# The last stage: VectorE weighs four experts in one instruction and TensorE adds them in PSUM, in batches of 4, 8, 8, 6, 4, 2 images

## The chip, the cores and the metric

The kernel runs on one core of a Trainium2 chip. The metric is the device time of one call in microseconds (us), the median over runs. An engine is named as the profile names it: PE is TensorE (PEld its weight loads), DVE is VectorE, ACT is ScalarE, POOL is GpSimd, SP is SyncE.

## The reference

A window attention over 32 images of 32x32 tokens with 128 features, then a layer over all 32,768 tokens in which a graph attention (524,288 edges and a self loop for each token) gives each token 16 values (four heads by four experts), from which the two experts of each token and their weights follow. Every expert is computed for every token, and the two chosen are added up by weight. The last part is what the change touches:

```python
agg = jax.ops.segment_sum(msg, dst, num_segments=M).reshape(M, HEADS * NUM_EXPERTS) + b_gat
scores = _layernorm(agg, ln_gamma, ln_beta).reshape(M, HEADS, NUM_EXPERTS).mean(1)
scores = scores.reshape(Bc, Nc, NUM_EXPERTS)
topk_s, topk_i = jax.lax.top_k(scores, TOP_K)
w = jax.nn.softmax(topk_s, axis=-1)
out = jnp.zeros_like(x)
for ei in range(NUM_EXPERTS):
    g = jnp.where(topk_i == ei, w, 0.0).sum(-1)
    hh = jax.nn.gelu(x @ W1[ei] + b1[ei], approximate=False)
    out = out + g[..., None] * (hh @ W2[ei] + b2[ei])
```

To this sum the kernel adds the attention's output `x2_rows`, the residual. M is 32,768, TOP_K is 2, NUM_EXPERTS and HEADS are 4.

## The kernel before

Three stages run one after another. `attention` fills the first 1,976 us of the profiled span. `edges` takes until about 10,820 us: 64 chunks, in each of which POOL gathers 68 x 128 rows of neighbours (L1602), VectorE builds one-hot operands (L1418, L1419) for a histogram on TensorE (L1651), and TensorE computes the experts of 512 tokens: eight products of 128x512 f32 into `hbank` (L1658), a gelu on ScalarE after each (L1627), and the second layer into `ybank` (L1667), which VectorE reads (L1431). It leaves in DRAM the sums of the graph attention by sorted edge, `state_rows` (24 values a row), and the four experts' outputs of each token, `expert_out`. `combine` is the last stage, and the only one that the change touches.

`combine` works on 32 images. An image is 8 tiles (`TILES`) of 128 tokens, and the four experts' outputs of an image are 128 partitions x 4,096 f32 (`ye`, 2,048 KB), its residual 128 x 1,024 (`xr`, 512 KB). Images are grouped in batches by `SIZES`, here four of eight. The engines' programs are written out by hand, each in order, with semaphores between them:

- POOL (L1793) gathers for each tile of a batch the 128 rows of `state_rows` into `srow`, which has two buffers, taken by turns of batches. So from the third batch on it first waits (`s_read`, L1790) until VectorE has read that buffer, by the third instruction of an earlier batch's `gates` (L1823). The 192 gathers of the first three batches are not held by a batch that is being weighed: the third waits only for the start of the first batch's gates.
- VectorE runs `gates(k)` (L1819 to L1861), a chain of 55 instructions over all tiles of the batch in which nearly each waits for the one before (`link`, by `s_step`): the mean of messages, layer norm with a square root by four Newton steps, the scores, the rank of each expert by comparing all six pairs (L1850 to L1852, with `beat` as the outcome of a comparison), and the weights `gate`, for which ScalarE takes an exponential (L1780).
- ScalarE then multiplies two or three of an image's four experts in place by their weights (`weigh`, L1773), one activation of 128x128 for each tile and expert, 16 or 24 an image.
- VectorE multiplies and adds the other one or two (L1878, eight instructions of 128x128 an expert) onto the residual, and adds ScalarE's two or three (L1885, one instruction of 128x1024 an expert).
- SP loads images into six buffers (`BUFS`, L1749, L1750) ahead of their use, stores each finished image (L1757), and then loads the image six later into the buffer that was freed.

TensorE does nothing in this stage. A batch's images begin when its gates are done; the next batch's gates begin when VectorE has finished the last image.

Of the kernel before, what the change touches and what calls it, by code (L numbers as in the profile page):

```python
# [25 lines left out]
P = 128  # L26
BANK = 512
# [1658 lines left out]
def combine(nc, state_rows, ix, expert_out, x2_rows, b_gat, gamma, beta, out):  # L1686
# [4 lines left out]
    SIZES = (8, 8, 8, 8)  # L1691
# [5 lines left out]

    def by_vector(m):

        return 2 - m % 2  # L1700

    with ExitStack() as ctx:
# [20 lines left out]
        beat = sb("beat", [P, BT])  # L1723
# [12 lines left out]
        s_scaled = sem("s_scaled")  # L1736
        s_res = sem("s_res")
# [25 lines left out]
        @block.scalar  # L1763
        def _(act):
            def weigh(k, m):
                b = m % BUFS

                act.wait_ge(s_ye[b], 16 * (m // BUFS) + 16)
                for x in range(by_vector(m), EXPERTS):
                    for t in range(TILES):  # L1770
                        part = ye[b][:, t, x * P:(x + 1) * P]
                        g = (m - FIRST[k]) * TILES + t
                        last = act.activation(part, part, ACT.Copy, scale=gate[:, g, x:x + 1])  # L1773
                last.then_inc(s_scaled, 1)

            for k in range(BATCHES):
                tiles = SIZES[k] * TILES

                act.wait_ge(s_lo, k + 1)
                act.activation(gate[:, 0:tiles, :], gate[:, 0:tiles, :], ACT.Exp).then_inc(s_ex, 1)  # L1780
                act.wait_ge(s_gate, k + 1)
                for m in range(FIRST[k], FIRST[k] + SIZES[k]):
                    weigh(k, m)

        @block.gpsimd
        def _(pool):
            for k in range(BATCHES):
# [9 lines left out]
        def _(dve):  # L1797
# [8 lines left out]
            def gates(k):  # L1806
# [41 lines left out]
                for u in range(EXPERTS):  # L1848
                    for v in range(u + 1, EXPERTS):
                        link(dve.tensor_tensor(beat[:, 0:N], sc[:, 0:N, u], sc[:, 0:N, v], ALU.is_ge))  # L1850
                        dve.tensor_tensor(rank[:, 0:N, v], rank[:, 0:N, v], beat[:, 0:N], ALU.add)  # L1851
                        link(dve.scalar_tensor_tensor(out=rank[:, 0:N, u], in0=rank[:, 0:N, u], scalar=1.0, in1=beat[:, 0:N],  # L1852
                                                      op0=ALU.add, op1=ALU.subtract))
# [9 lines left out]

            for k in range(BATCHES):
                gates(k)
                for m in range(FIRST[k], FIRST[k] + SIZES[k]):
                    b = m % BUFS
                    dve.wait_ge(s_ye[b], 16 * (m // BUFS) + 16)
                    dve.wait_ge(s_xr[b], 16 * (m // BUFS) + 16)
                    if m >= BUFS:  # L1870

                        dve.wait_ge(s_st[b], 16 * (m // BUFS))
                    tile0 = (m - FIRST[k]) * TILES
                    for x in range(EXPERTS):
                        if x < by_vector(m):
                            for t in range(TILES):
                                before = xr[b][:, t, :] if x == 0 else res[b][:, t, :]
                                last = dve.scalar_tensor_tensor(out=res[b][:, t, :], in0=ye[b][:, t, x * P:(x + 1) * P],  # L1878
                                                                scalar=gate[:, tile0 + t, x:x + 1], in1=before,
                                                                op0=ALU.mult, op1=ALU.add)  # L1880
                        else:
                            if x == by_vector(m):

                                dve.wait_ge(s_scaled, m + 1)
                            last = dve.tensor_tensor(res[b][:, :, :], res[b][:, :, :], ye[b][:, :, x * P:(x + 1) * P], ALU.add)  # L1885
# [46 lines left out]
```

## Time and profile before

| what | value |
|---|---|
| time, median of 3 runs | 11302.15 us (11301.26 to 11305.25) |
| the profiled execution | 11406.52 us |
| its span | 11404.8 us |
| `combine` in the span | from 10824 us, some 580 us |
| granted TensorE clock, mean of the span | 0.63 of full speed |
| busy, of the span | PE 37%, PEld 20%, DVE 47%, ACT 19%, POOL 43% |

The profile is of one execution. A row of a timeline gives the start in us from the span's start, the duration, engine, line of the kernel, operation, the tiles written and read with their shapes, the count of instructions that the row joins, and in brackets how long the engine stood idle before it and what ended that. "issue" there means that the engine waited for nothing that the profile shows, "remote" for something that it cannot name. The shares of the whole span say little on `combine`, which is 5% of it; the stage is read by itself.

### The profile page before, as it was taken

The numbers are of one execution on the slowest core, as the hardware profiler recorded it, in microseconds if no ns is written. First come the engines' busy times: TensorE is split into PE (matmuls) and PEld (weight loads), VectorE is DVE, ScalarE is ACT, GpSimd is POOL, SyncE is SP. The second block draws the span as 40 slices with busy tenths as digits, with TensorE's granted clock in tenths as the row PEclk, the third lists the DMA queues.
The fourth block names the chain that finished last, engine by engine and source line by source line (L and its number), as shares of the span: only waits on it lengthen the run. The fifth ranks groups of instructions, "written<-read, shape, count | busy, mean of one in ns | idle before, by whom it ended". The sixth has DMA issues, their size and how long they took to land. (4 is left out here: it accounts for less than half of the span.)

```text
span 11404.8 us, 104675 instructions
## 1 busy us (share of the span) xinstructions
PE 4230.9 (37%) x31385; PEld 2300.7 (20%) x31448; DVE 5397.3 (47%) x14623; ACT 2169.7 (19%) x4631; POOL 4862.3 (43%) x5600
## 2 busy tenths in 40 slices
PE   6899987223222222222222223322222222222300
PEld 4666665011111111111111111111111111111100
DVE  9999998233333333333333333333333333333437
ACT  5777775000000000000000000000000000000015
POOL 3222221644444444444444444444444444444261
PEclk8999998555555555555555555555555555555555
DMA  1222222000001110100000000000110100010147
GB/s 51 59 59 59 59 59 64 16 22 22 22 22 25 27 22 22 22 22 22 22 22 22 22 22 22 22 22 22 29 23 22 22 22 22 22 22 22 32 136 220
DMA packets 503856, 419.15 MB, mean 37 GB/s; under 512 B 160546, under 2 KB 400338, under 8 KB 502866
## 3 DMA queue, kind: packets, MB, share of 16 engines
q1 hardware_dynamic: 355842, 356.89, 9.9%
q0 software_dynamic: 147552, 56.96, 4.3%
q8 instruction: 186, 3.05, 0.1%
q14 instruction: 276, 2.26, 0.1%
HBM read 203.44 MB, written 176.45 MB: 33 GB/s over the span
## 5 line engine op out<-in xcount | busy, mean ns | idle before, releaser
L1602 POOL DMA_INDIRECT edge_G<-node_rows,edge_src x4352 | 4113.1, 945 | 4601.1 <-DVEq L1359 3293.7
L1651 PE MATMUL edge_cbank<-edge_ohh,edge_ohl 128*128 128x256 bf16 x4096 | 1481.1, 396 | 6159.5 <-DVE edge_ohh L1419 5207.8
L1419 DVE TENSOR_SCALAR edge_ohh<-edge_iob,edge_dlf 128x256 bf16<-128x256 bf16 x4096 | 1220.1, 300 | 2169.1 <-issue 2168.9
L1418 DVE TENSOR_SCALAR edge_ohl<-edge_iob,edge_dlf 128x128 bf16<-128x128 bf16 x4096 | 1107.5, 271 | 2159.5 <-issue 2114.5
L1651 PEld LDWEIGHTS edge_cbank<-edge_ohh,edge_ohl 128*128 128x128 bf16 x4096 | 434.4, 106 | 7199.7 <-DVE edge_ohh L1419 5948.5
L1627 ACT ACTIVATE edge_hid<-edge_hbank,edge_b1c 128x512 f32<-128x512 f32 x512 | 351.7, 687 | 7228.5 <-PE edge_hbank L1658 7199.7
L1431 DVE TENSOR_TENSOR edge_yo<-edge_ybank,edge_b2r 128x512 f32<-128x512 f32 x256 | 177.0, 692 | 1003.5 <-PE edge_ybank L1667 940.1
L569 POOL TENSOR_TENSOR attn_nw<-attn_st 128x8 f32<-128x8 f32 x64 | 42.4, 662 | 1409.6 <-DVE attn_st L1024 1409.6
L1658 PE MATMUL edge_hbank<-edge_xt,edge_w 128*128 128x512 f32 x1024 | 601.4, 738 | 29.2 <-ACT edge_hid L1627 16.3
L1667 PE MATMUL edge_ybank<-edge_w,edge_hid 128*128 128x128 f32 x4096 | 477.7, 278 | 76.3 <-ACT edge_hid L1627 62.0
L1667 PEld LDWEIGHTS edge_ybank<-edge_w,edge_hid 128*128 128x128 f32 x4096 | 465.7, 193 | 130.0 <-issue 100.6
L1035 DVE TENSOR_TENSOR attn_keys<-attn_keys 128x1024 f32<-128x1024 f32 (+1 forms) x340 | 477.2, 1404 | 8.7 <-DVE attn_keys L1040 0.5
L1040 DVE TENSOR_TENSOR attn_keys<-attn_keys 128x1024 f32<-128x1024 f32 (+1 forms) x340 | 475.9, 1400 | 0.1
L1125 DVE TENSOR_REDUCE attn_mx<-attn_score 128x16 f32<-128x1024 f32 (+1 forms) x272 | 314.5, 1156 | 86.3 <-PE attn_score L892 52.8
L892 PE MATMUL attn_score<-attn_km,attn_qT 64*64 64x256 f32 x4096 | 293.5, 400 | 86.5 <-DVE attn_S L1127 77.4
L1127 DVE TENSOR_TENSOR attn_S<-attn_score,attn_mx 128x1024 f32<-128x1024 f32 (+1 forms) x272 | 316.0, 1162 | 9.3
L1793 POOL DMA_INDIRECT comb_srow<-state_rows,end_index x256 | 248.1, 969 | 130.8 <-issue 77.4
L926 PE MATMUL attn_out<-attn_vx,attn_pT 128*64 128x34 f32 x8192 | 297.5, 228 | 14.0 <-DVE attn_att L1114 14.0
L911 PE MATMUL attn_turn<-attn_ident,attn_S 128*128 128x128 f32 x2048 | 292.4, 286 | 0.8 <-ACT attn_pT L758 0.8
L758 ACT ACTIVATE attn_pT<-attn_turn 128x1024 f32<-128x1024 f32 (+1 forms) x272 | 268.0, 985 | 130.1 <-PE attn_turn L911 128.0
L751 ACT ACTIVATE attn_S<-attn_S 128x1024 f32<-128x1024 f32 (+1 forms) x272 | 276.9, 1018 | 29.1 <-DVE attn_S L1127 27.4
L1658 PEld LDWEIGHTS edge_hbank<-edge_xt,edge_w 128*128 128x128 f32 x1024 | 205.6, 232 | 378.0 <-ACT edge_hid L1627 272.3
(268 smaller groups left out, 6001.4 us busy)
## 6 DMA issues: line engine op xcount, KB each, us to landing
edge_G<-node_rows,edge_src POOLq DMA_INDIRECT x4352
expert_out<-edge_yo SPq DMA_DIRECT2D x64, 1024.0 KB
comb_ye<-expert_out SPq DMA_DIRECT2D x32, 2048.0 KB
state_rows<-edge_O SPq DMA_DIRECT2D x64, 816.0 KB, 3.6
attn_km<-attn_kT SPq DMA_DIRECT2D x1024, 32.0 KB, 2.0
attn_xin<-in_x SPq DMA_DIRECT2D x32, 512.0 KB, 4.4
attn_xres<-in_x SPq DMA_DIRECT2D x32, 512.0 KB, 5.4
x_rows<-attn_x SPq DMA_DIRECT2D x32, 512.0 KB, 3.4
```

The lines of the kernel that those rows point to most:

```text
L926: last = pe.matmul(out_bank[e * WTOK:(e + 1) * WTOK, j % OUT_SLOTS, c:c + VW], pT[j % 2][:, st, g, e * WTOK:(e + 1) * WTOK], vx[st][:, 2 * ...
L1035: return dve.tensor_tensor(out, a, b, ALU.min)
L1040: return dve.tensor_tensor(out, a, b, ALU.max)
L1125: dve.tensor_reduce(top, scores, AX_X, ALU.max).then_inc(s_mx, 1)
L1127: dve.tensor_tensor(S[j % RING_S][:, :, lo:hi, :, :].rearrange("p a s h k -> p a (s h) k"), scores, top.unsqueeze(3).to_broadcast([P, 2, ( ...
L1418: dve.tensor_scalar(ohl[:, t % RING, :], iob[:, 0:P], dlf[:, 0, t:t + 1], None, ALU.is_equal)
L1419: dve.tensor_scalar(ohh[:, t % RING, :], iob[:, :], dlf[:, 1, t:t + 1], None, ALU.is_equal).then_inc(s_oh, 1)
L1602: pool.indirect_dma_start(G[b][:, t, :], None, node_rows, bass.IndirectOffsetOnAxis(ap=src[b][:, t:t + 1], axis=0)).then_inc(s_g[b][2 * t ...
L1627: act.activation(hid[:, k, :], hbank[k % 2][:, :], ACT.Gelu, bias=b1c[:, k:k + 1]).then_inc(s_ge, 1)
L1651: pe.matmul(cbank[b][:, 0:HI], ohl[:, t % RING, :], ohh[:, t % RING, :], start=(t == 0), stop=(t == HC - 1)).then_inc(s_ohp, 1)
L1658: pe.matmul(hbank[k % 2][:, :], w1[:, k // HB, (k % HB) * P:(k % HB + 1) * P], xt[b][:, :], start=True, stop=True).then_inc(s_l1, 1)
L1667: last = pe.matmul(ybank[t % 2][:, x * P:(x + 1) * P], hid[:, x * HB + h, t * P:(t + 1) * P], w2[:, x, h, :], start=(h == 0), stop=(h == H ...
```

## The change

Four things change in `combine`, nothing elsewhere.

The batches are 4, 8, 8, 6, 4 and 2 images. An image's four experts are weighed by VectorE in one in-place multiplication of 128x4096 (`weigh`, new L1876) with the weights broadcast over the features. TensorE adds the four up: for each half of the tiles four products of 128x512 f32 with the identity matrix as the stationary operand, accumulated in PSUM (`total`, two buffers, new L1782). VectorE then adds that sum to the residual (`result`, new L1886). Within a batch VectorE's order is weigh(m), result(m-1), weigh(m+1), and so on. ScalarE keeps only the exponential. POOL builds the identity ahead of its first gather. In `gates` the ranks are found by distance: for d = 1, 2, 3 all pairs of experts that are d apart in one comparison, then one addition and one combined step, nine instructions for eighteen.

```diff
-    SIZES = (8, 8, 8, 8)
+    SIZES = (4, 8, 8, 6, 4, 2)
...
+        ident = sb("ident", [P, P])
+        total = [ctx.enter_context(nc.psum_tensor(f"comb_total{i}", [P, TILES * P], F32)) for i in range(2)]
...
-                for m in range(FIRST[k], FIRST[k] + SIZES[k]):
-                    weigh(k, m)
+
+        @block.tensor
+        def _(pe):
+            pe.wait_ge(s_ident, 2)
+            for m in range(IMAGES):
+                b = m % BUFS
+                if m >= 2:
+
+                    pe.wait_ge(s_res, m - 1)
+                pe.wait_ge(s_scaled, m + 1)
+                for h in range(2):
+                    for x in range(EXPERTS):
+                        last = pe.matmul(total[m % 2][:, h * BANK:(h + 1) * BANK], ident[:, :],
+                                         ye[b][:, h * TILES // 2:(h + 1) * TILES // 2, x * P:(x + 1) * P],
+                                         start=x == 0, stop=x == EXPERTS - 1)
+                last.then_inc(s_total, 1)
...
-                for u in range(EXPERTS):
-                    for v in range(u + 1, EXPERTS):
-                        link(dve.tensor_tensor(beat[:, 0:N], sc[:, 0:N, u], sc[:, 0:N, v], ALU.is_ge))
...
+                for d in range(1, EXPERTS):
+
+                    won = beat[:, 0:N, 0:EXPERTS - d]
+                    link(dve.tensor_tensor(won, sc[:, 0:N, 0:EXPERTS - d], sc[:, 0:N, d:EXPERTS], ALU.is_ge))
+                    link(dve.tensor_tensor(rank[:, 0:N, d:EXPERTS], rank[:, 0:N, d:EXPERTS], won, ALU.add))
...
+            def weigh(k, m):
+                b = m % BUFS
+                dve.wait_ge(s_ye[b], 16 * (m // BUFS) + 16)
+                at = (m - FIRST[k]) * TILES
+                parts = ye[b][:, :, :].rearrange("p t (x d) -> p t x d", d=P)
+                dve.tensor_tensor(parts, parts, gate[:, at:at + TILES, :].unsqueeze(3).to_broadcast([P, TILES, EXPERTS, P]),
+                                  ALU.mult).then_inc(s_scaled, 1)
+
+            def result(m):
...
+                dve.wait_ge(s_total, m + 1)
+                dve.tensor_tensor(res[b][:, :, :], total[m % 2][:, :].rearrange("p (t d) -> p t d", d=P), xr[b][:, :, :],
+                                  ALU.add).then_inc(s_res, 1)
...
-                    b = m % BUFS
-                    dve.wait_ge(s_ye[b], 16 * (m // BUFS) + 16)
...
+                    weigh(k, m)
+                    if m > FIRST[k]:
+                        result(m - 1)
+                result(m)
```

Three places show how this stands on the engines. On TensorE, at the end of its program, what the difference of the two kernels shows (a row "x256" joins equal instructions; `comb_total` is the accumulator in PSUM):

```order
 L1683 MATMUL edge_cbank<-edge_ident,edge_total 128x20
 L1179 UNCONDITIONAL_BRANCH
+L1771 UNCONDITIONAL_BRANCH
+L1782 MATMUL comb_total<-comb_ye,comb_ident 128x512 x256
+L1698 UNCONDITIONAL_BRANCH
```

TensorE, which ended with `edges`, now has 256 products, eight for each of 32 images.

On VectorE, in the first batch's gates before, from the maximum of the scores on, the first two of six pairs:

```order
L1847 TENSOR_REDUCE comb_mx<-comb_sc 128x64
L1850 TENSOR_TENSOR comb_beat<-comb_sc 128x64 [waits comb_s_step]
L1851 TENSOR_TENSOR comb_rank<-comb_rank,comb_beat 128x64 [waits comb_s_step]
L1852 SCALAR_TENSOR_TENSOR comb_rank<-comb_rank,comb_beat 128x64
L1850 TENSOR_TENSOR comb_beat<-comb_sc 128x64 [waits comb_s_step]
L1851 TENSOR_TENSOR comb_rank<-comb_rank,comb_beat 128x64 [waits comb_s_step]
L1852 SCALAR_TENSOR_TENSOR comb_rank<-comb_rank,comb_beat 128x64
```

And now, with 32 tiles in the first batch, the whole of the ranks (`comb_beat` holds up to three comparisons):

```order
L1853 TENSOR_REDUCE comb_mx<-comb_sc 128x32
L1857 TENSOR_TENSOR comb_beat<-comb_sc 128x96 [waits comb_s_step]
L1858 TENSOR_TENSOR comb_rank<-comb_rank,comb_beat 128x32x3 [waits comb_s_step]
L1859 SCALAR_TENSOR_TENSOR comb_rank<-comb_rank,comb_beat 128x32x3 [waits comb_s_step]
L1857 TENSOR_TENSOR comb_beat<-comb_sc 128x32x2 [waits comb_s_step]
L1858 TENSOR_TENSOR comb_rank<-comb_rank,comb_beat 128x32x2 [waits comb_s_step]
L1859 SCALAR_TENSOR_TENSOR comb_rank<-comb_rank,comb_beat 128x32x2 [waits comb_s_step]
L1857 TENSOR_TENSOR comb_beat<-comb_sc 128x32 [waits comb_s_step]
L1858 TENSOR_TENSOR comb_rank<-comb_rank,comb_beat 128x32 [waits comb_s_step]
L1859 SCALAR_TENSOR_TENSOR comb_rank<-comb_rank,comb_beat 128x32 [waits comb_s_step]
```

The 18 instructions over 64 elements have become nine over up to 96, each of which waits for the one before.

On VectorE, before, the last instruction of the first gates and the first two images and a half:

```order
L1861 TENSOR_TENSOR comb_gate<-comb_gate,comb_mx 128x256 [waits comb_s_step]
L1878 SCALAR_TENSOR_TENSOR comb_res<-comb_ye,comb_gate,comb_xr 128x128 [waits comb_s_step,comb_s_xr0,comb_s_ye0]
L1878 SCALAR_TENSOR_TENSOR comb_res<-comb_ye,comb_gate,comb_xr 128x128 x7
L1878 SCALAR_TENSOR_TENSOR comb_res<-comb_ye,comb_gate,comb_res 128x128 [waits comb_s_step]
L1878 SCALAR_TENSOR_TENSOR comb_res<-comb_ye,comb_gate,comb_res 128x128 x7
L1885 TENSOR_TENSOR comb_res<-comb_res,comb_ye 128x1024 [waits comb_s_scaled,comb_s_step]
L1885 TENSOR_TENSOR comb_res<-comb_res,comb_ye 128x1024 [waits comb_s_step]
L1878 SCALAR_TENSOR_TENSOR comb_res<-comb_ye,comb_gate,comb_xr 128x128 [waits comb_s_xr1,comb_s_ye1]
L1878 SCALAR_TENSOR_TENSOR comb_res<-comb_ye,comb_gate,comb_xr 128x128 x7
L1885 TENSOR_TENSOR comb_res<-comb_res,comb_ye 128x1024 [waits comb_s_scaled,comb_s_step]
```

And now, the same place, with all four images of the first batch:

```order
L1868 TENSOR_TENSOR comb_gate<-comb_gate,comb_mx 128x128 [waits comb_s_step]
L1876 TENSOR_TENSOR comb_ye<-comb_ye,comb_gate 128x4096 [waits comb_s_step,comb_s_ye0]
L1876 TENSOR_TENSOR comb_ye<-comb_ye,comb_gate 128x4096 [waits comb_s_ye1]
L1886 TENSOR_TENSOR comb_res<-comb_total,comb_xr 128x1024 [waits comb_s_total,comb_s_xr0]
L1876 TENSOR_TENSOR comb_ye<-comb_ye,comb_gate 128x4096 [waits comb_s_ye2]
L1886 TENSOR_TENSOR comb_res<-comb_total,comb_xr 128x1024 [waits comb_s_total,comb_s_xr1]
L1876 TENSOR_TENSOR comb_ye<-comb_ye,comb_gate 128x4096 [waits comb_s_ye3]
L1886 TENSOR_TENSOR comb_res<-comb_total,comb_xr 128x1024 [waits comb_s_total,comb_s_xr2]
L1886 TENSOR_TENSOR comb_res<-comb_total,comb_xr 128x1024 [waits comb_s_total,comb_s_xr3]
```

The 11 or 18 instructions an image, with a wait on ScalarE's `comb_s_scaled`, have become two, with the wait on TensorE's `comb_s_total` behind the next image's weighing.

## Rows read from the trace of the kernel before

**Rows 1.** Windows: stretch, length; busy (instructions) PE PEld DVE ACT POOL; PEclk, DMA, GB/s.

```profile
10906.00:10962.70 56.70, 0.00 (x0) 0.00 (x0) 26.13 (x54) 0.42 (x1) 43.29 (x45) 0.50 0.08 10
10962.70:11108.40 145.70, 0.00 (x0) 0.00 (x0) 50.23 (x116) 56.34 (x160) 80.56 (x83) 0.50 0.48 139
...
11137.20:11236.50 99.30, 0.00 (x0) 0.00 (x0) 50.45 (x117) 51.48 (x160) 43.26 (x45) 0.50 0.60 182
11236.50:11264.70 28.20, 0.00 (x0) 0.00 (x0) 25.88 (x54) 0.42 (x1) 0.00 (x0) 0.50 0.87 273
11264.70:11318.80 54.10, 0.00 (x0) 0.00 (x0) 50.39 (x118) 46.83 (x160) 0.00 (x0) 0.50 0.87 275
...
11347.00:11405.00 58.00, 0.00 (x0) 0.00 (x0) 50.15 (x116) 46.81 (x160) 0.00 (x0) 0.50 0.58 184
```

**Rows 2.** Timeline, POOL: first gathers, 64th, first of the last batch, last.

```profile
10824.60 0.97 POOL L1793 DMA_INDIRECT comb_srow<-state_rows,end_index  x1 [9.51 <-PEq L1702]
...
10903.27 0.94 POOL L1793 DMA_INDIRECT comb_srow<-state_rows,end_index  x1 [0.30 <-issue]
...
11112.11 1.86 POOL L1793 DMA_INDIRECT comb_srow<-state_rows,end_index  x1 [43.86 <-DVEq L1823]
...
11193.01 0.94 POOL L1793 DMA_INDIRECT comb_srow<-state_rows,end_index  x1 [0.30 <-issue]
```

**Rows 3.** Timeline, VectorE: start of the first gates, rank steps there, and in the second.

```profile
10905.66 0.29 DVE L1819 TENSOR_SCALAR comb_l<-comb_srow 128x256 f32<-128x256 f32 x1 [91.85 <-DMA comb_srow<-state_rows,end_index]
...
10929.05 0.27 DVE L1850 TENSOR_TENSOR comb_beat<-comb_sc 128x64 f32<-128x64 f32 x1 [2.17 <-issue]
...
10933.24 0.30 DVE L1850 TENSOR_TENSOR comb_beat<-comb_sc 128x64 f32<-128x64 f32 x1 [2.35 <-remote]
...
11129.20 0.27 DVE L1850 TENSOR_TENSOR comb_beat<-comb_sc 128x64 f32<-128x64 f32 x1
...
11129.98 0.27 DVE L1850 TENSOR_TENSOR comb_beat<-comb_sc 128x64 f32<-128x64 f32 x1
```

**Rows 4.** Timeline, ScalarE's weighing in the first, second and third batch.

```profile
10971.72 0.40 ACT L1773 ACTIVATE comb_ye<-comb_ye,comb_gate 128x128 f32<-128x128 f32 x1 [1.01 <-issue]
...
11202.11 0.40 ACT L1773 ACTIVATE comb_ye<-comb_ye,comb_gate 128x128 f32<-128x128 f32 x1 [0.31 <-issue]
...
11264.72 2.44 ACT L1773 ACTIVATE comb_ye<-comb_ye,comb_gate 128x128 f32<-128x128 f32 x8 [2.05 <-DVEq L1862]
```

**Rows 5.** The page, costliest groups: busy us, mean ns, idle before and its releaser.

```profile
L1419 DVE TENSOR_SCALAR edge_ohh<-edge_iob,edge_dlf 128x256 bf16<-128x256 bf16 x4096 | 1220.1, 300 | 2169.1 <-issue 2168.9
```

**Rows 6.** Timeline, ScalarE's gelus in `edges`: first chunk, and one of the twenties.

```profile
2131.70 0.69 ACT L1627 ACTIVATE edge_hid<-edge_hbank,edge_b1c 128x512 f32<-128x512 f32 x1 [4.92 <-remote]
...
5193.84 0.69 ACT L1627 ACTIVATE edge_hid<-edge_hbank,edge_b1c 128x512 f32<-128x512 f32 x1 [0.17 <-PE edge_hbank L1658]
```

**Rows 7.** Timeline, first chunks of `edges`: POOL's last gather, VectorE's first reading.

```profile
2151.67 0.94 POOL L1602 DMA_INDIRECT edge_G<-node_rows,edge_src  x1 [0.30 <-issue]
...
2173.80 1.29 DVE L1431 TENSOR_TENSOR edge_yo<-edge_ybank,edge_b2r 128x512 f32<-128x512 f32 x2 [63.39 <-remote]
```

**Rows 8.** The page, costliest groups: the expert products of `edges`.

```profile
L1658 PE MATMUL edge_hbank<-edge_xt,edge_w 128*128 128x512 f32 x1024 | 601.4, 738 | 29.2 <-ACT edge_hid L1627 16.3
...
L1658 PEld LDWEIGHTS edge_hbank<-edge_xt,edge_w 128*128 128x128 f32 x1024 | 205.6, 232 | 378.0 <-ACT edge_hid L1627 272.3
```

**Rows 9.** Durations of two VectorE lines, min/median/max in ns.

```profile
L1885 DVE TENSOR_TENSOR comb_res<-comb_res,comb_ye x80: 1224/1225/1227, 10985.7 to 11399.5; 128x1024 f32<-128x1024 f32 x80
...
L1397 DVE TENSOR_TENSOR edge_msg<-edge_G,edge_wbank x64: 2792/2794/2796, 2189.3 to 10797.6; 128x1088 f32<-128x1088 f32 x64
```

**Rows 10.** Windows and one gelu in a later chunk of `edges`; PEclk is third from the end.

```profile
5189.00:5191.00 2.00, 2.00 (x3) 0.73 (x3) 0.00 (x0) 0.69 (x1) 0.00 (x0) 0.50 0.00 0
5193.00:5198.00 5.00, 4.61 (x10) 1.19 (x8) 0.00 (x0) 3.77 (x6) 0.00 (x0) 1.00 0.00 0
...
5191.57 0.69 ACT L1627 ACTIVATE edge_hid<-edge_hbank,edge_b1c 128x512 f32<-128x512 f32 x1 [1.02 <-PE edge_hbank L1658]
```

More of the change, by code:

```diff
@@ L1722, in combine @@
         sc = sb("sc", [P, BT, EXPERTS])
-        beat = sb("beat", [P, BT])
+        beat = sb("beat", [P, BT, EXPERTS - 1])
+        ident = sb("ident", [P, P])
+        total = [ctx.enter_context(nc.psum_tensor(f"comb_total{i}", [P, TILES * P], F32)) for i in range(2)]
         rank = sb("rank", [P, BT, EXPERTS])
@@ L1736, in combine @@
         s_scaled = sem("s_scaled")
+        s_ident = sem("s_ident")
+        s_total = sem("s_total")
         s_res = sem("s_res")
@@ L1764, in _ @@
         def _(act):
-            def weigh(k, m):
-                b = m % BUFS
[L1768 to L1774, printed above, removed]
             for k in range(BATCHES):
@@ L1780, in _ @@
                 act.activation(gate[:, 0:tiles, :], gate[:, 0:tiles, :], ACT.Exp).then_inc(s_ex, 1)
-                act.wait_ge(s_gate, k + 1)
-                for m in range(FIRST[k], FIRST[k] + SIZES[k]):
-                    weigh(k, m)
+        @block.tensor
[12 more added lines that the diff above has]
+                last.then_inc(s_total, 1)
         @block.gpsimd
         def _(pool):
+            pool.memset(ident[:, :], 0.0).then_inc(s_ident, 1)
+            pool.wait_ge(s_ident, 1)
+            pool.affine_select(out=ident[:, :], in_=ident[:, :], compare_op=ALU.not_equal, fill=1.0,
+                               base=0, pattern=[[-1, P]], channel_multiplier=1).then_inc(s_ident, 1)
             for k in range(BATCHES):
@@ L1847, in gates @@
                 link(dve.tensor_reduce(mx[:, 0:N], sc[:, 0:N, :], AX_X, ALU.max))
-                for u in range(EXPERTS):
-                    for v in range(u + 1, EXPERTS):
-                        link(dve.tensor_tensor(beat[:, 0:N], sc[:, 0:N, u], sc[:, 0:N, v], ALU.is_ge))
-                        dve.tensor_tensor(rank[:, 0:N, v], rank[:, 0:N, v], beat[:, 0:N], ALU.add)
-                        link(dve.scalar_tensor_tensor(out=rank[:, 0:N, u], in0=rank[:, 0:N, u], scalar=1.0, in1=beat[:, 0:N],
-                                                      op0=ALU.add, op1=ALU.subtract))
+                for d in range(1, EXPERTS):
+                    won = beat[:, 0:N, 0:EXPERTS - d]
+                    link(dve.tensor_tensor(won, sc[:, 0:N, 0:EXPERTS - d], sc[:, 0:N, d:EXPERTS], ALU.is_ge))
+                    link(dve.tensor_tensor(rank[:, 0:N, d:EXPERTS], rank[:, 0:N, d:EXPERTS], won, ALU.add))
+                    link(dve.scalar_tensor_tensor(out=rank[:, 0:N, 0:EXPERTS - d], in0=rank[:, 0:N, 0:EXPERTS - d], scalar=1.0, in1=won,
+                                                  op0=ALU.add, op1=ALU.subtract))
                 link(dve.tensor_scalar(rank[:, 0:N, :], rank[:, 0:N, :], 2.0, None, ALU.is_lt))
@@ L1866, in _ @@
                 for m in range(FIRST[k], FIRST[k] + SIZES[k]):
-                    b = m % BUFS
-                    dve.wait_ge(s_ye[b], 16 * (m // BUFS) + 16)
[L1869 to L1885, printed above, removed]
-                        if x < EXPERTS - 1:
-                            link(last)
-                    last.then_inc(s_res, 1)
+                    weigh(k, m)
+                    if m > FIRST[k]:
+                        result(m - 1)
+                result(m)
 def window_attention_graph_experts(nc, x, w_qkv, b_qkv, w_o, b_o, w_gat, att_src, att_dst, b_gat,
```

6 lines of the change are left out of this document (4 added, 2 removed).

## The prediction

> **What bounds the kernel now.** I cut the last stage at the points where VectorE's gates end and where its additions end, and read the table of windows [rows 1]. It holds four `gates` (the first 56.7 us, the third 28.2, the others much like the third) and four batches of eight images: 145.7, 99.3, 54.1 and, with the last store, 58.0. The batches contain the same 50 us of VectorE and 47 to 56 us of ScalarE work, yet cost 145.7, 99.3 and 54.1 us; what differs is POOL, which ran 83, 45 and no gathers in them. So the stage has two limits: with no gathers it is bound by VectorE and ScalarE together (54.1/8 = 6.8 us an image), and beside gathers by something else.
>
> The timelines show what. POOL gathers 128 rows every 1.25 us ((10903.27 - 10824.60)/63) [rows 2]. Beside that, ScalarE's 0.40 us activations come 1.40 us apart with 1.01 us of "issue" before each, against eight in 2.44 us later [rows 4]; VectorE's rank steps, three instructions, come every 4.19 us against 0.78 [rows 3]: 1.40 us an instruction on either engine. It does not begin at once: `gates(0)` begins at 10905.66 and is some 30 instructions in when the first long gap stands ahead of 10929.05 [rows 3]. Nor does it stop at once: ScalarE is quick again from 11202.11, 8 us after the last gather ended (11193.01 + 0.94) [rows 2, 4]. I take it to belong to the timed runs too: in `edges` the same gaps ahead of one of two such VectorE lines (L1419) add up to 2169 us of "issue" [rows 5], most of it while POOL gathers; were that the profiler's doing, the median would lie far more than 104 us (0.9%) under the profiled time.
>
> TensorE under gathers is seen once, at the start of `edges`: ScalarE gets one `hbank` every 5.61 us (4.92 idle + 0.69) and every 0.86 us when free (0.17 + 0.69) [rows 6]. One such 128x512 f32 product is two MATMUL and two LDWEIGHTS (1024 of each for 64 chunks x 8 products) [rows 8], so 5.61 is again 1.40 for each of four. After the last gather there (2151.67 + 0.94) the reader of the next products starts only at 2173.80: 21 us [rows 7].
>
> **The change part by part**, on the profiled execution's own clock, whose span ends at 11404.8 (the call took 1.7 us more, and 104 us more than the median; I carry the difference over to the median).
>
> *The first batch is four images.* `gates(0)` waits for 32 gathers, not 64: 32 x 1.25 = 40 us less, and 0.5 us for building `ident` (an estimate: two small POOL instructions). It begins at 10866.2.
>
> *Ranks.* 9 instructions for 18. Free, that is 1.5 us of the 28.2: six groups of 0.78 [rows 3] against three of about 1.05 for their wider operands. Under gathers `gates(0)` cost 28.5 us more than the free one, over its last 25 instructions, 1.14 each; 16 are left, so 18. Wide instructions grow with the batch, nine of 1,024 elements at 1.22 us each of which 1.07 grows, and about half of the remaining 15 us of busy time: 17 us of the 26.7. That makes the gates 26.7, 22.4, 18.1 and 13.8 us for 8, 6, 4 and 2 images. There are now six instead of four: free, 126 us against 113. The first costs 18.1 + 18.2 and ends at 10902.5.
>
> *Weighing.* One 128x4096 instruction. From 1.225 us for 1,024 elements [rows 9], and a fixed part of 0.16, it is 4.4 us; the dearest row, a multiplication with a broadcast operand at 2.79 us for 1,088 [rows 9], makes it 10.5. I take 4.4: the first is the nearer in layout. With `result` at 1.2 us VectorE needs 5.6 us an image. `result(m-1)` waits for TensorE behind `weigh(m)`; behind it stands only `weigh(m+1)`, so TensorE always has one weighed image ahead. ScalarE keeps the six exponentials.
>
> *Adding up on TensorE.* 8 products an image. Free they cost 0.86 us each at a granted clock of 1.00 and 1.71 (1.02 + 0.69) at 0.50 [rows 6, 10], 6.85 or 13.7 us an image. The clock stands at 0.50 in the whole stage before [rows 1]; in `edges` it rose to 1.00 after a few products back to back [rows 10], so I add 2.4 us for each batch that begins cold. A free batch of n images is then 4.4 + 2.4 + 6.85 n + 1.2 us: 62.8 for eight, against 54.1 before. Under gathers an image is 8 x 5.61 = 44.9 us, with the first image of a stretch free, as VectorE's first 30 instructions were. ScalarE before needed only 20 x 1.40 = 28. This is the price on which the forecast rests: the work moves to the engine that issues the most instructions for it, 32 an image, in just the stretch where an instruction costs 1.40 us.
>
> *POOL.* It still issues 256 gathers. A gather that began while VectorE ran a 1.2 us instruction with two SBUF inputs took 1.86 us instead of 0.94 [rows 2]. If a 4.4 us weigh holds one up likewise, each costs POOL up to 3.5 us; I take half, 5 us for the three in the first batch and 3 for the next. The Trainium skill (SBUF — State Buffer, "Who interferes with whom") says that such an instruction contends with a POOL one that reads SBUF, under an exclusive lock, but infers that descriptor generation is not stalled by it; by that inference the 8 us would be none. The row of 1.86 us speaks for some lock.
>
> *SP* issues the same loads and stores; `weigh` needs `ye` as ScalarE did, and six buffers cover it.
>
> *The sum.* The 160 gathers that need no wait end at 10825.1 + 160 x 1.25 + 5 = 11030, completions are late for 21 us more, so TensorE is free at 11051; since 10907 it did 144/44.9 = 3.2 images, and the fourth with the flush. Batch 0 ends at 11052 (before: eight images at 11108.4). `gates(1)` to 11079; the 48 gathers of batch 3 start in it at 11056, as their like did at 11112.11 in the gates before, end at 11119 and weigh on TensorE until 11127. Batch 1: weighed 11083.5, first image 11093, 0.8 image until 11127, the other 6.2 at 6.85, then 1.2: 11171. `gates(2)` to 11198, batch 2 beside 32 gathers until 11223: 11270. `gates(3)` to 11293; the last 16 gathers cost nothing; six images to 11342. `gates(4)` 18.1 and four images 35.4: 11396. `gates(5)` 13.8 and two images 21.7: 11431. Last store 3.9 (58.0 - 54.1) [rows 1]: 11435. That is +30 us, or 11302 + 30 = **11332**. If the lag after each burst is 21 us rather than 8, it is +61 (11363).
>
> **The rivals.**
>
> *R1, TensorE is not held.* If its completions pass beside the gathers, and only VectorE's linked instructions are slow, batch 0 ends at 10902.5 + 35.4 = 10938; `gates(1)` starts with its 96 rows at 10951 and ends slow at 10996, batch 1 at 11059, `gates(2)` (slow again) 11104, batch 2 11167, then 22.4 + 49, 18.1 + 35.4, 13.8 + 21.7 and 3.9: 11331, that is -74 us, 11228: faster. For it: only one of an image's 32 instructions signals anyone. Against it: ScalarE's activations signalled once in 16 or 24 and were slow one by one [rows 4]. It decides from the point where an image costs under some 28 us beside gathers.
>
> *R2, only the first batch is held.* If the bursts of 48 and 32 gathers are too short to delay TensorE, batches 1 and 2 cost 62.8 each, and the end is 11396: -9 us, 11293, no difference.
>
> *R3, TensorE stays at 0.50.* Then 13.7 us an image for the 26 or so free ones: +30 + 26 x 6.85, less the six 2.4s, about +194, 11496. Against it the clock's rise in `edges` at the same kind of product [rows 10].
>
> *R4, weighing costs the dear price.* 10.5 + 1.2 = 11.7 us of VectorE an image against 6.85: some 26 x 4.9 = +127 on top, 11459. For it: one operand is read from a broadcast [rows 9].
>
> **How the numbers follow.** Forecast 0.42, from 11332 to 11363 by the lag. R2 0.15, R1 0.16, R3 and R4 0.09 together. The remaining 0.18 is an instruction price for TensorE between nothing and 1.40 us, which lands between R1 and the forecast: 0.11 within 0.2%, 0.07 faster. A difference under 0.2% (22.6 us) cannot be told from none here. Slower: 0.42 + 0.09 = 0.51. Same 0.15 + 0.11 = 0.26. Faster 0.16 + 0.07 = 0.23. The range goes from R1 (11228) with 6 us under it for a POOL lock that does not exist, to the forecast's upper end with a second lock's cost, 11385; R3 and R4 and half of what is faster than R1 lie outside.
>
> **What would show it.** `gates(0)` begins 40 us earlier and has 9 slow rank steps. Weigh: 4.4 us (R4: 10.5). In the first batch `result` waits on TensorE for about 45 us an image (R1: under 10), and the batch ends some 20 us after the 160th gather rather than at once. Batches 1 and 2 near 92 and 73 us (R2: 63). The granted clock is 1.00 from the second or third product of the free batches (R3: 0.50). The forecast is wrong if the first batch ends before 11000, or if TensorE is not what the second waits for.

## The result and the profile after

The changed kernel takes 11240.54 us (median of 5 runs, 11230.39 to 11250.34) against 11302.15 us: a ratio of 0.9945, interval 0.9931 to 0.9960. It is faster by 62 us. The forecast was 11332 us, slower by 30.

Its profiled execution has a span of 11228.6 us, 176 us less than the one of before, and that number misleads. The first gather of `combine` stands at 10723.43 us in it and at 10824.60 in [rows 2]: 101 of the 176 us lie ahead of the stage, in code that did not change. The experiments below ran on four occasions, on which the kernel before took 11388, 11383, 11407 and 11308 us. So I compare the stage itself, from its first gather to the end of the span: **580.2 us before, 505.2 after, 75 less**. Every time of a stage below is read in this way from one profile, and gates and batches from the starts of VectorE's instructions. The same code can read some us otherwise: e8, e9 and e10 below leave the changed `combine` as it is, behind other `edges`, and its stage reads 501.2, 518.4 and 503.7 us there.

The windows of the changed kernel, cut at its gates and batches, up to the end of batch 2 (columns as in [rows 1]):

```profile
10723.40:10768.20 44.80, 0.00 (x0) 0.00 (x0) 0.00 (x0) 0.00 (x0) 34.09 (x36) 0.50 1.02 320
10768.20:10786.50 18.30, 0.00 (x0) 0.00 (x0) 16.10 (x47) 0.31 (x1) 13.74 (x15) 0.50 0.39 111
10786.50:10821.80 35.30, 29.33 (x64) 12.72 (x64) 22.35 (x8) 0.00 (x0) 30.12 (x18) 0.89 0.60 181
10821.80:10858.40 36.60, 0.00 (x0) 0.00 (x0) 0.00 (x0) 0.00 (x0) 27.56 (x30) 0.54 0.64 186
10858.40:10903.90 45.50, 0.00 (x0) 0.00 (x0) 24.94 (x47) 0.42 (x1) 35.02 (x35) 0.50 0.08 10
10903.90:10974.10 70.20, 60.96 (x128) 26.22 (x128) 44.48 (x16) 0.00 (x0) 59.53 (x36) 0.88 0.75 230
10974.10:11001.30 27.20, 0.00 (x0) 0.00 (x0) 24.93 (x47) 0.42 (x1) 20.80 (x22) 0.52 1.06 331
11001.30:11064.10 62.80, 56.91 (x128) 24.88 (x128) 44.47 (x17) 0.00 (x0) 48.81 (x28) 0.94 0.83 249
```

Beside the forecast's own steps (us), with the experiment e1 that is explained below:

| part | forecast | after | e1 |
|---|---|---|---|
| first gather to `gates(0)` | 42 | 45 | 45 |
| `gates(0)`, batch 0 | 36, 150 | 18, 35 | 18, 154 |
| wait for rows | 0 | 37 | 0 |
| `gates(1)`, batch 1 | 27, 92 | 45, 70 | 27, 89 |
| `gates(2)`, batch 2 | 27, 72 | 27, 63 | 27, 72 |
| the last three gates and batches, store | 165 | 164 | 166 |
| stage | 610 | 505 | 598 |

Batch 0 beside gathers, which the forecast put at 45 us an image, runs at the free price: VectorE's `result` comes every 6.86 us, after short waits for TensorE.

```profile
10799.94 1.23 DVE L1886 TENSOR_TENSOR comb_res<-comb_total,comb_xr 128x1024 f32<-128x1024 f32 x1 [4.65 <-PE comb_total L1782]
10801.08 4.42 DVE L1876 TENSOR_TENSOR comb_ye<-comb_ye,comb_gate 128x4096 f32<-128x4096 f32 x1
10806.80 1.23 DVE L1886 TENSOR_TENSOR comb_res<-comb_total,comb_xr 128x1024 f32<-128x1024 f32 x1 [1.30 <-PE comb_total L1782]
```

What is new stands on POOL. Its timeline at the first two weighs:

```profile
10786.49 0.94 POOL L1799 DMA_INDIRECT comb_srow<-state_rows,end_index  x1 [0.30 <-issue]
10787.74 4.03 POOL L1799 DMA_INDIRECT comb_srow<-state_rows,end_index  x1 [0.31 <-issue]
10792.08 4.03 POOL L1799 DMA_INDIRECT comb_srow<-state_rows,end_index  x1 [0.30 <-issue]
10796.41 0.95 POOL L1799 DMA_INDIRECT comb_srow<-state_rows,end_index  x1 [0.30 <-issue]
```

VectorE's row of these two weighs, joined:

```profile
10786.49 8.80 DVE L1876 TENSOR_TENSOR comb_ye<-comb_ye,comb_gate 128x4096 f32<-128x4096 f32 x2 [0.15 <-issue]
```

And the groups of the stage (busy us, mean ns, idle before; L1799 are the gathers, which took 248.1 us before, 969 ns in the mean):

```profile
L1799 POOL DMA_INDIRECT comb_srow<-state_rows,end_index x256 | 331.7, 1296 | 83.9 <-issue 83.9
...
L1876 DVE TENSOR_TENSOR comb_ye<-comb_ye,comb_gate 128x4096 f32<-128x4096 f32 x32 | 140.9, 4420 | 1.1 <-DVE comb_gate L1868 0.4 <-issue 0.2
```

A gather that begins during a weigh takes 4.03 us or more instead of 0.94, and ends 0.82 us after the weigh does. That is all that is left of the weigh, not half of it, and it happens at 25 of the 26 weighs that begin before the last gather: with a few shorter delays, 331.7 - 248.1 = 84 us more POOL time. Once the weighs come every 6.9 us, POOL does about three gathers in that time, one each 2.3 us instead of 1.25; over the whole of batch 1 it is one each 2.0 us.

Theories, then. **P**: the slow stretch (1.40 us an instruction on VectorE, ScalarE and TensorE) needs gathers in dense succession; a weigh holds POOL, thins them out and so ends the slow stretch. **T**, the forecast's R1: TensorE is never held. **L**: the slow stretch comes only where the loads of images do not run (`gates(1)` above are slow with the DMA engines at 0.08, `gates(2)` are not with the engines at 1.06).

### The profile page after: what moved, and what is told of

Its sections match the earlier page's. It is cut to its first block and busy times, and to the rows that moved or that the text cites. A ratio compares the mean times of both kernels' runs of the same rounds, so it can differ in the third digit from the quotient of the medians.

```text
span 11228.6 us, 104782 instructions
## 1 busy us (share of the span) xinstructions
PE 4436.4 (40%) x31960; PEld 2386.5 (21%) x31960; DVE 5368.5 (48%) x14279; ACT 1971.2 (18%) x3993; POOL 4964.2 (44%) x5602
## 5 line engine op out<-in xcount | busy, mean ns | idle before, releaser
L1658 PE MATMUL edge_hbank<-edge_xt,edge_w 128*128 128x512 f32 x1024 | 565.9, 697 | 28.3 <-issue 19.1
L1799 POOL DMA_INDIRECT comb_srow<-state_rows,end_index x256 | 331.7, 1296 | 83.9 <-issue 83.9
L1782 PE MATMUL comb_total<-comb_ye,comb_ident 128*128 128x512 f32 x512 | 235.6, 623 | 279.5 <-DVE comb_ye L1876 246.4
```

The costliest lines, as they stand in the source:

```text
L1658: pe.matmul(hbank[k % 2][:, :], w1[:, k // HB, (k % HB) * P:(k % HB + 1) * P], xt[b][:, :], start=True, stop=True).then_inc(s_l1, 1)
L1782: last = pe.matmul(total[m % 2][:, h * BANK:(h + 1) * BANK], ident[:, :], ye[b][:, h * TILES // 2:(h + 1) * TILES // 2, x * P:(x + 1) * P] ...
L1799: pool.indirect_dma_start(srow[k % 2][:, t, :], None, state_rows, bass.IndirectOffsetOnAxis(ap=ix[:, at:at + 1], axis=0)).then_inc(s_rows[ ...
```

## The hold taken away: e1

```diff
+pgate = ctx.enter_context(nc.psum_tensor("comb_pgate", [P, BT, EXPERTS], F32))
...
-link(dve.tensor_tensor(gate[:, 0:N, :], gate[:, 0:N, :], by_token(mx[:, 0:N], EXPERTS), ALU.mult))
+link(dve.tensor_tensor(pgate[:, 0:N, :], gate[:, 0:N, :], by_token(mx[:, 0:N], EXPERTS), ALU.mult))
...
-dve.tensor_tensor(parts, parts, gate[:, at:at + TILES, :].unsqueeze(3).to_broadcast([P, TILES, EXPERTS, P]),
+dve.tensor_tensor(parts, parts, pgate[:, at:at + TILES, :].unsqueeze(3).to_broadcast([P, TILES, EXPERTS, P]),
```

> The changed kernel, but the last step of the gates writes the weights into PSUM and weigh reads them there, so that weigh has one SBUF operand. Theory P (a weigh holds POOL's gather for its 4 us, which paces the gathers and so keeps the 1.40 us an instruction away): the gathers under a weigh go back from 4.03 to 0.95 us, the slow stretch comes back, TensorE needs up to 45 us an image in batch 1 and the stage grows from 505 us to 520 to 560. Theory L (the slow stretch sets in only where no loads of images run): nothing of that, the gathers end some 80 us earlier, gates(1) starts up to 12 us earlier, the stage is 490 to 500 us. Theory T (TensorE is never held): like L.

The time is 11407.97 us, 1.0013 (1.0004 to 1.0023) of the kernel before, and the stage 597.8 us. A weigh costs the same (4412 ns), its gathers do not notice it, and TensorE's sums come 44.8 us apart. First POOL beside the first weigh, then VectorE in batch 0:

```profile
10883.86 0.94 POOL L1800 DMA_INDIRECT comb_srow<-state_rows,end_index  x1 [0.30 <-issue]
10885.11 0.94 POOL L1800 DMA_INDIRECT comb_srow<-state_rows,end_index  x1 [0.30 <-issue]
...
10904.69 1.22 DVE L1887 TENSOR_TENSOR comb_res<-comb_total,comb_xr 128x1024 f32<-128x1024 f32 x1 [13.32 <-issue]
...
10949.49 1.22 DVE L1887 TENSOR_TENSOR comb_res<-comb_total,comb_xr 128x1024 f32<-128x1024 f32 x1 [39.25 <-remote]
...
10994.28 1.23 DVE L1887 TENSOR_TENSOR comb_res<-comb_total,comb_xr 128x1024 f32<-128x1024 f32 x1 [39.24 <-remote]
```

T falls: TensorE is held, at 44.8 us an image where the forecast had 44.9. The two kernels, at 505 and 598 us, differ only in where the weights lie, and with it in whether a weigh holds a gather. That reading weights from PSUM should itself slow TensorE is ruled out by e7 below, where they lie there too and batch 0 takes 35.4 us. The last column of the table above is e1: but for `gates(0)` it is the forecast.

## The same without a weigh: e2, e5, e11, e16

The kernel before, with POOL slowed by an instruction of its own (an iota over N columns into a tile that nothing reads) after each gather from the second batch on; in e16 one long one after every 16th. N is 1024 in e2, 256 in e5, 64 in e11 and 4096 in e16.

```diff
 pool.indirect_dma_start(srow[k % 2][:, t, :], None, state_rows,
                         bass.IndirectOffsetOnAxis(ap=ix[:, at:at + 1], axis=0)).then_inc(s_rows[k % 2], 16)
+if k > 0:
+    pool.iota(idle[:, :], pattern=[[1, N]], base=0, channel_multiplier=0).then_inc(s_idle, 1)
+    paced[0] += 1
+    pool.wait_ge(s_idle, paced[0])
```

> The kernel before, but POOL does a 128x1024 iota of its own after each gather from the second batch on, so that a gather comes every 2.3 us or so instead of 1.25. Theory P: ScalarE's activations in the first batch come 0.3 us apart instead of 1.40, rank steps of the first gates 0.8 us a pair instead of 4.2, and the first batch takes 55 to 70 us instead of 146. Theory L: activations stay 1.40 us apart while gathers run without loads.

> The kernel before (weighing by ScalarE and VectorE, four batches of eight) with a 128x256 iota after each gather from the second batch on: about 1.5 us a gather instead of 1.25. Theory P, if a pause of 0.25 us in 1.5 is enough: no slow stretch, batches of 54 us, each batch then waits for its rows (64 x 1.5 = 96 us a batch against 82 of work), and the stage takes 450 to 470 us against 580 before and 505 after. If such a pause is too short: gates(0) 57 us and the first batch over 120 us, the stage 590 us or more. What the change does on TensorE would then be worth nothing by itself in the first case.

> The kernel before with a 128x64 iota after each gather of combine from the second batch on (e5 had 128x256): if still no slow stretch, batches of 54 us and a shorter wait for rows, the stage 450 to 480 us against 506 in e5; if the pause is too short now, gates(0) 57 us, the first batch over 120 us and the stage over 570.

> The kernel before with one pause of 4 us (a 128x4096 iota) after every 16th gather of combine from the second batch on: the same mean rate as e11 (1.5 us a gather) in another shape, the shape of a weigh's hold. If the mean rate decides, the first batch takes 54 to 65 us as in e11 and the stage 480 to 510. If it is the distance from one gather to the next, the slow stretch stays between the pauses: gates(0) over 45 us, the first batch over 90 us, the stage over 540.

| | N | `gates(0)` | batch 0 | stage |
|---|---|---|---|---|
| before | none | 57 | 146 | 580 |
| e2 | 1024 | 33 | 54 | 611 |
| e5 | 256 | 29 | 54 | 507 |
| e11 | 64 | 40 | 61 | 476 |
| e16 | 4096, every 16th | 32 | 58 | 467 |

The slow stretch is gone in e2 and e5 and nearly so in e11 and e16. In the groups of e5's stage, ScalarE's 640 activations stand idle for 8.2 us in all, where they stood 137.7 us before, 128.3 of them by "issue":

```profile
L1776 ACT ACTIVATE comb_ye<-comb_ye,comb_gate 128x128 f32<-128x128 f32 x640 | 187.3, 386 | 8.2 <-DVEq L1869 8.2
```

P stands without TensorE, and where something else than a weigh thins the gathers. e2 shows its price: gathers every 2.3 us make the later batches wait 61 to 63 us each for rows. In e5 they still wait 28 to 34 us each, so that its stage missed the 450 to 470 us that I had expected. e5, with ScalarE and VectorE weighing as before, takes 506.5 us, what the change takes (505.2), and is timed at 0.9935 (0.9916 to 0.9954) of before, the change at 0.9945. e16 against e11 answers what in the hold does it: with four-microsecond pauses and sixteen gathers, most of them at 1.25 us, between them, all but seven of the first batch's 160 activations come about 0.29 us apart. So it is not the distance from one gather to the next, but their rate over a longer time. How long a time, no run here shows: it is less than a chunk of `edges`, where the kernel before is held although its 68 gathers in 136 us are only one each 2.0 us, and a pause after every 16 gathers is often enough. I had put e16 at 480 to 510, and 467 is under that; its gathers in batch 0 came 1.57 us apart in the mean, those of e11 1.64.

## Rival L: e3

```diff
 for m in range(BUFS):
     load(m)
+for j in range(14):
+    sp.dma_start(more[j], expert_out[j]).then_inc(s_more, 16)
```

> The kernel before, with 14 more copies of 2 MB (an image's expert_out to a DRAM buffer that nothing reads) queued on SP behind the first six loads, so that the DMA engines stay busy until about 10960 us or longer. Theory L: the first gates take 28 us instead of 57 and the activations behind them come 0.3 us apart as long as the copies run. Theory P and T: gates and activations stay slow (57 us, 1.40 us).

The copies held up the gathers' own transfers, so that the rows came 142 us after the first gather instead of 81, and the stage took 580.5 us. `gates(0)` came out at 28.8 us, as L has it, though the copies' packets had ended at its start. ScalarE was quick for 24 activations and then slow again, 1.40 us apart, the first batch 113 us. The slow activations began with no load running, and went on when loads ran again; the last row is a window of them, with columns as in [rows 1]:

```profile
10950.35 0.29 DVE L1824 TENSOR_SCALAR comb_l<-comb_srow 128x256 f32<-128x256 f32 x1 [153.32 <-DMA comb_srow<-state_rows,end_index]
...
10990.85 0.40 ACT L1778 ACTIVATE comb_ye<-comb_ye,comb_gate 128x128 f32<-128x128 f32 x1 [1.00 <-issue]
...
11005.00:11015.00 10.00, 0.00 (x0) 0.00 (x0) 0.00 (x0) 3.17 (x8) 7.55 (x9) 0.50 0.72 226
```

Eight activations in 10 us beside 226 GB/s: L as I had put it, only where no loads run, does not hold. That busy DMA engines put the slow stretch off is still possible. It can't replace P, since e2, e5 and e16 end the slow stretch without any load more, and e1 brings it back without any less.

## Batches alone, and the change without them: e4, e6, e12

e4 is the kernel before with this edit; e6 is the changed kernel with the same edit backwards; e12 is e6 with the iota of e5.

```diff
-SIZES = (8, 8, 8, 8)
+SIZES = (4, 8, 8, 6, 4, 2)
```

> The kernel before with the batches of 4, 8, 8, 6, 4, 2 alone. By the rows of before: gates(0) starts 40 us earlier, two more gates cost some 14 to 18 us each, ScalarE stays at 1.40 us an activation beside gathers (28 us an image): the time within 20 us of before's median, 11285 to 11325. If the batches are what the change gains by, it falls to 11250 or less.

> The changed kernel with the old batches of 8, 8, 8, 8. Theory P: the weighs pace the gathers in every batch, the images cost 6.9 us each, the first gates begin 81 us after the first gather (45 after the change) and the other batches do not wait for rows for more than 15 us: the stage takes 485 to 515 us against 505 for the change, so the batches give next to nothing. If the batches matter, it takes over 525.

> e6 (the changed kernel with batches of 8, 8, 8, 8) with a 128x256 iota after each gather from the second batch on. If e6's first batch of 173 us is the slow stretch that its rare weighs did not break, it falls to 63 to 66 us and the stage from 574 to 510 to 530 us. If the batch of eight is slow for another reason, it stays over 150.

e4: 0.9982 (0.9971 to 0.9992), 23 us less than the kernel before on its occasion where I had expected at most 20, the stage 559.0 us, 21 less. e6: 0.9982 (0.9964 to 0.9999), the stage **574.0 us**; P as I had put it says 485 to 515, and that was wrong. Its `gates(0)` takes 45 us and its first batch 173:

```profile
10944.83 1.23 DVE L1886 TENSOR_TENSOR comb_res<-comb_total,comb_xr 128x1024 f32<-128x1024 f32 x1 [16.40 <-remote]
10945.97 4.42 DVE L1876 TENSOR_TENSOR comb_ye<-comb_ye,comb_gate 128x4096 f32<-128x4096 f32 x1
10988.92 1.23 DVE L1886 TENSOR_TENSOR comb_res<-comb_total,comb_xr 128x1024 f32<-128x1024 f32 x1 [38.53 <-remote]
```

The images are held at 44 us. A weigh then holds POOL for 4 us in 44, which thins out very little. So the hold works both ways: images that run quickly hold POOL often and stay quick; images that run slowly hold it rarely and stay slow. With four images first, the gates have 46 instructions on half the tiles and begin after 45 us of gathers instead of 81; in the profile of the change they run free (18.3 us), and the first weigh comes before the slow stretch. In the changed kernel's batch 1, which began after slow gates (45.5 us), the first sum came after a wait of 10.16 us and the next after 2.22:

```profile
10922.81 1.23 DVE L1886 TENSOR_TENSOR comb_res<-comb_total,comb_xr 128x1024 f32<-128x1024 f32 x1 [10.16 <-remote]
10923.95 4.42 DVE L1876 TENSOR_TENSOR comb_ye<-comb_ye,comb_gate 128x4096 f32<-128x4096 f32 x1
10930.59 1.23 DVE L1886 TENSOR_TENSOR comb_res<-comb_total,comb_xr 128x1024 f32<-128x1024 f32 x1 [2.22 <-remote]
```

It got out where e6 did not. A quick start is not needed for that. In e10, whose `combine` is the change's, even `gates(0)` was slow (43.3 us), and the first sums of batch 0 came late, yet it got out too, after 55.8 us, and the stage took 503.7 us:

```profile
8476.50 1.23 DVE L1891 TENSOR_TENSOR comb_res<-comb_total,comb_xr 128x1024 f32<-128x1024 f32 x1 [15.02 <-remote]
...
8492.02 1.23 DVE L1891 TENSOR_TENSOR comb_res<-comb_total,comb_xr 128x1024 f32<-128x1024 f32 x1 [9.97 <-PE comb_total L1787]
...
8500.59 1.22 DVE L1891 TENSOR_TENSOR comb_res<-comb_total,comb_xr 128x1024 f32<-128x1024 f32 x1 [2.97 <-remote]
```

So first waits of 10.16 and 15.02 us got out and one of 16.40 did not. What decides, I could not show. It may differ from one execution of e6 to the next: three of its ten took 11318 to 11330 us, the other seven 11369 to 11390, and the profile is of one of the seven. e12 gives the other half: with the gathers thinned by POOL itself, e6's first batch falls to 62.6 us, as expected. But the stage stays at 573.8, not 510 to 530, because weighs and iotas together slow POOL to the point where each batch waits 38 to 41 us for rows.

So the change's 75 us are not the batches alone (21), and the arithmetic with the old batches gave 6 in the one execution profiled (580.2 to 574.0). They need the hold: without it (e1) the new batches and the new arithmetic together take 598. That the weighs took hold in a first batch of four, and not in one of eight, is what the profiles show; why is open.

## What the arithmetic is worth without a slow stretch: e7, e13, e15

e7 is e1 with a 128x256 iota after every gather. e13 is the kernel before with the new batches, e15 is e1; both with a 128x64 iota in `combine` and a 128x192 one in `edges` (next section).

> As e1_gate_psum (weigh does not hold POOL), with a 128x256 iota after every gather, about 1.5 us a gather. Theory P: the pause of POOL, not which engine makes it, is what frees TensorE: the images come back to 6.9 us in all batches and the stage to 485 to 510 us from 598. If 0.25 us in 1.5 is too short a pause, it stays at 590 to 640.

> The kernel before with the batches of 4, 8, 8, 6, 4, 2 (no TensorE in combine, old ranks), a 128x192 iota after each gather of edges and a 128x64 iota after each gather of combine. With no slow stretch left, by the rows of e4 and e11: rows at +46, gates 135 us in all, images at 6.75 us, a wait of some 44 us for the second batch's rows (96 x 1.43): combine 450 to 470 us; edges as in e10 (100 us a chunk): 8810 to 8840 us in all.

> The changed kernel with the weights in PSUM (e1: weigh holds no gather) and the same two pacings as e13_old_math_paced. If the change's own arithmetic (TensorE's 6.85 us an image and 5 us of ramp and drain a batch against 6.75) is worth nothing once no slow stretch is there: combine 475 to 495 us, 15 to 35 us more than e13. If it is worth something of its own, less than e13.

e7: 0.9956 (0.9941 to 0.9971), the stage 516.1 us against e1's 597.8: POOL's own pause does for TensorE what the weigh's hold does, 35.4 us for batch 0; I had expected 485 to 510, and the wait for the second batch's rows (47.5 us) makes the rest. e13 and e15: 475.0 and 490.7 us of stage. With nothing held, one instruction for the weighing and TensorE for the sum are **16 us slower** than ScalarE and VectorE were, and 14 us in the timed medians (8874.37 and 8859.98). The batches are longer by 49 us in all (63.3 to 64.0 us for eight images against 53.7); the shorter gates give back 9 of that and shorter waits for rows 25. e15 is within what I had expected, e13 five us over it. The forecast's sum for free batches (62.8 against 54.1) is borne out.

## The slow stretch in `edges`: e8, e9, e10, e14

P says that `edges`, with 64 x 68 gathers, loses far more by it than `combine`. The edit is in its gather loop, in the changed kernel (in e14 in the kernel of e13). N is 256 in e8, 64 in e9, 128 in e14 and 192 in e10. e8 has one slice and a wait after each iota as well; the others write 68 separate slices and wait once a chunk.

```diff
 for t in range(TC):
     pool.indirect_dma_start(G[b][:, t, :], None, node_rows,
                             bass.IndirectOffsetOnAxis(ap=src[b][:, t:t + 1], axis=0)
                             ).then_inc(s_g[b][2 * t // TC], 16)
+    pool.iota(idle[:, t, :], pattern=[[1, N]], base=0, channel_multiplier=0).then_inc(s_idle, 1)
```

> The changed kernel with a 128x256 iota after each gather of the stage edges, about 1.5 us a gather or a little more. Theory P: VectorE's one-hot instructions there come 0.2 to 0.4 us apart instead of 1.40, and a chunk takes 68 x 1.5 + 20 = 122 us instead of 136: some 700 to 900 us less in all. If such pauses are too short, a chunk takes 150 us or more, 900 us more in all.

> The changed kernel; in the stage edges a 128x64 iota after each gather, without a wait between them: about 1.4 us a gather instead of 1.25 (the pacing of e8 had come to 2.1). Theory P, if so short a pause is enough: one-hot pairs 0.4 us apart instead of 2.8, a chunk of 68 x 1.4 + 20 = 115 us instead of 136, some 1300 us less in all. If it is too short: chunks of 140 to 150 us, 300 to 900 us more.

> As e9_edges_light with an iota of 128x192: about 1.5 us a gather. Theory P: no slow stretch, a chunk of 68 x 1.5 + 20 = 122 us, some 850 us less in all. If the pause is too short: 150 us a chunk, 900 us more.

> As e13_old_math_paced with an iota of 128x128 in edges, about 1.37 us a gather between e9's 1.31 (slow stretch partly there) and e10's 1.42 (none). If the edge lies under 1.37: a chunk of 95 us, some 250 us less than e13. If it lies over: chunks of 110 us or more, 600 us more.

| | us from gather to gather (median) | us a chunk | time (us), and before on that occasion |
|---|---|---|---|
| before | 1.25 | 136 | |
| e9 | 1.31 | 128 | 10809.73, 11406.95 |
| e14 | 1.37 | 122 | 10369.77, 11308.15 |
| e10 | 1.42 | 99 | 8870.19, 11406.95 |
| e8 | 2.10 | 147 | 11903.3, 11383.07 |

A chunk's time is POOL's, from the first gather of the stage to its last, over 64. The page's row of the second one-hot instruction answers to [rows 5]; it reads in e9:

```profile
L1421 DVE TENSOR_SCALAR edge_ohh<-edge_iob,edge_dlf 128x256 bf16<-128x256 bf16 x4096 | 1302.6, 320 | 1494.6 <-issue 1493.7
```

In e14:

```profile
L1421 DVE TENSOR_SCALAR edge_ohh<-edge_iob,edge_dlf 128x256 bf16<-128x256 bf16 x4096 | 1331.8, 331 | 803.6 <-issue 801.0
```

And in e10, with the gathers' row ahead of it:

```profile
L1606 POOL DMA_INDIRECT edge_G<-node_rows,edge_src x4352 | 4226.6, 971 | 740.4 <-issue 694.0
...
L1421 DVE TENSOR_SCALAR edge_ohh<-edge_iob,edge_dlf 128x256 bf16<-128x256 bf16 x4096 | 1473.2, 371 | 78.2 <-issue 76.2
```

The 2169 us of "issue" fall to 1494, 801 and 76. In e10 POOL no longer waits for VectorE at all: 3293.7 us of waiting for L1359 in the kernel before are gone, the gathers run on from chunk to chunk, 1.46 us apart in the mean, and a chunk takes 68 x 1.46 = 99 us. I had expected 122, with POOL still waiting 20 us a chunk. e8 lost since its waits made a gather 2.1 us. e9 and e14 stay between: more of the slow stretch left means a longer chunk, though POOL is quicker. For e9 I had expected 115 us a chunk, or 140 to 150; e14 came out as for an edge above 1.37 us, but 1510 us above e13 and not 600.

**e13 is the version that beats both**: 8859.98 us against 11308.15, a ratio of 0.7837 (0.7824 to 0.7850), with nothing of the change but its batches. e15, with the change's arithmetic, is at 0.7850 (0.7836 to 0.7863).

## Why the prediction was wrong

- *Rows 40 us earlier, ranks, free prices*: right. 45 against 81 us; gates of 27.2 against 28.7; the weigh 4.42 us for a forecast of 4.4; an image 6.87 for 6.85; the granted clock 0.88 to 0.94 in the batches, so most of the time at the upper of its two levels. R3 and R4 are out. The 37 us that batch 1 waited for its rows were in no term of the sum.
- *"Under gathers an image is 8 x 5.61 = 44.9 us"*: right as a price (44.8 in e1, 44 in e6), wrong as a property of gathers. I took it from a stretch of `edges` where POOL gathers every 1.25 us, and carried it to one where it gathers every 2.3.
- *"I take half, 5 us for the three in the first batch"*: this is the step that failed. The lock was the rest of the weigh, at least 3.1 us more at each of 25. But the mistake was not its size: I entered it as a delay of POOL's, on the debit side, and kept 44.9 us an image beside it. What a slower POOL does to the engines that it slows was not asked, though the same rows said that they are slow only beside POOL. Batch 0, forecast at 150 us, took 35.3 with the hold and 154 without it (e1), and the stage, forecast at 610, took 505 and 598.
- *What is known of that lock*: the Trainium skill (SBUF — State Buffer, "Who interferes with whom") has a VectorE instruction with two SBUF inputs contend with a POOL instruction that reads SBUF, under an exclusive lock for the whole instruction. The 25 held gathers agree, and with one SBUF input fewer (e1) none was held. The Trainium skill's inference on descriptor generation, which the prediction had set against the lock, need not bear on these gathers: each also reads its 128 indices (`end_index`) from SBUF. Whether that reading or the descriptor generation was held, no run here shows.
- *`gates(0)` slow by 18 us*: it ran free. I had counted the instructions until the slowing, not the time that gathers had run by then. In e10, where the gathers of `edges` end 37 us before those of `combine` begin and not 127, it was slow (43.3 us).
- *R1*: its -74 us is the stage's -75, by another way, and so by luck. It had TensorE never held; e1 and e6 show it held. That its `gates(1)` of 45 us (10951 to 10996) was right (45.5) does not save it. The measured 11240.54 us lie inside the stated range only because R1 set its lower end.
- That the slow stretch is in the timed runs and not only in profiled ones: borne out. The medians of the kernel before and of e13, which has no slow stretch, differ by 2448 us, their profiled spans by 2547; my argument from the 104 us was weak, since about as much (101 us) lies ahead of the stage between two profiles of unchanged code.

## What to carry to other kernels

If several engines issue small instructions at one and the same dull pace beside one busy engine, ask how that pace depends on the busy engine's rate, before asking what the instructions cost: here gathers that POOL issued 1.46 us apart instead of 1.25 made the kernel's time 22% shorter (e13). An edit that slows the busy engine by accident can then win for a reason that has nothing to do with its purpose, and only an experiment that removes the accident (e1) tells. Compare a stage with itself between profiles, since unchanged stages moved by 101 us between two of them.

## What was not expected of the hardware

The edge is sharp: with a gather each 1.37 us (the median; 1.39 in the mean) VectorE's one-hots still lost 801 us to "issue" (e14), with one each 1.42 us (1.46) 76 (e10). How far TensorE and ScalarE are held by themselves at 1.37 us, I did not read. A long POOL instruction can also hold VectorE. In e16's timeline of VectorE, beside an iota of 3.56 us, an instruction with one input took 3.75 us, which elsewhere takes 0.29:

```profile
10920.40 3.75 DVE L1851 TENSOR_SCALAR comb_sc<-comb_sc 128x256 f32<-128x256 f32 x1
```

This line met an iota in three of the four gates and was held each time; instructions with two inputs, 128x1024 of them too, ran beside such iotas in their usual 0.34 and 1.23 us. What it is that fills up beside dense gathers, empties 8 to 21 us after them as the prediction reads it, and may be put off by busy DMA engines (e3), no run here shows; it is open.
